# Routed experts computed on expert-sorted blocks of chosen rows instead of on every token

### What does this kernel compute?

```python
x = x + attn_a(ln(x))   # 16 heads, rotary, softmax over all keys, causal mask behind it
x = x + ffn(ln(x))
x = x + attn_b(ln(x))   # 16 heads, causal window of 256
x = x + ffn(ln(x))      # the same weights again

def ffn(xf):                                  # xf: S = 2048 rows x C = 1024
    shared = (silu(xf @ sg.T) * (xf @ su.T)) @ sd.T          # hidden 2048
    scores = sigmoid(xf @ router_w.T)                        # 16 experts
    # 2 of 4 groups are chosen, and among their experts the 4 best of each token
    w = scores[topk] / scores[topk].sum()
    combine = zeros(S, 16); combine[token, topk_idx] = w
    g = einsum('sc,ech->esh', xf, gate_w)                    # hidden 256 per expert
    u = einsum('sc,ech->esh', xf, up_w)
    hw = silu(g) * u * combine.T[:, :, None]
    return shared + einsum('esh,ehc->sc', hw, down_w)
```

### What does the change do?

The residual becomes tokens by features; LayerNorm takes its statistics on VectorE and transposes the normalised rows on TensorE. In a feed-forward stage each chosen pair of token and expert gets a slot in a list sorted by expert, in which every expert starts at a multiple of 128: 80 blocks of 128 rows hold any routing. GpSimd scatters the normalised rows to their slots in DRAM (`xs`, zeroed once at the start) with 64 indirect transfers of 128 rows; each block is then read transposed, multiplied by its own expert's gate, up and down weights, and its result stored in `ys`; at the end 64 indirect gathers fetch the rows of each token tile, and VectorE adds them with their weight. The weights of a block come by an indirect load into one of two buffers (`RW = 2`); where the block two before it had the same expert, the indices lie out of bounds and nothing is moved. The shared part runs in two halves of 1024 tokens: the first ahead of the blocks, with the ranking among its units, the gate and up of the second between the blocks, its down projection among the gathers. The barrier behind the casts is gone: each matrix waits for its own cast.

```diff
+    xs = nc.dram_tensor("xs", [NB * 128, H], BF16, kind="Internal").ap()
+    ys = nc.dram_tensor("ys", [NB * 128, H], F32, kind="Internal").ap()
...
+        k.dma("y", sb["cbf_sb"][:], ap["cbf"], "dcst")
+        cst_tok[0] = k.dma("y", sb["cf_sb"][:], ap["cf"], "dcst")
+        for t in range(NT):
+            xt[t] = k.dma("y", sb["x"][:, t * H:(t + 1) * H], ap["xin"][t], f"dx{t}")
-        if need_attn:
-            for n in scw:
-                k.dma("g", scw[n], ap[n].rearrange("a p c j -> a p (c j)"), "awcast")
-        if need_ffn:
-            k.dma("g", sc["sgsu"], ap["sgsu"], "fcst")
-            k.dma("g", sc["sd"], ap["sd"], "fcst")
-            for e2 in range(4):
-                k.dma("g", sc["expgu"][4 * e2:4 * e2 + 4], ap["expgu"][4 * e2:4 * e2 + 4], "fcst")
-            k.dma("g", sc["dwcc"], ap["dwcc"], "fcst")
...
+
+        tz = k.op("v", lambda e: e.memset(sb["zt"][:], 0.0), inc="vec")
+        for a_ in range(2):
+            zero_tok[0] = k.dma("y", xs[:, 512 * a_:512 * a_ + 512].rearrange("(b p) c -> p b c", p=128),
+                                sb["zt"][:].rearrange("p (b c) -> p b c", b=1).broadcast_to(
+                                    (128, NB, 512)), "dz", waits=[tz])
+        for n in AMATS:
+            k.dma("g", scw[n], ap[n].rearrange("a p c j -> a p (c j)"), f"awc_{n}")
+        k.dma("g", sc["sgsu"], ap["sgsu"], "fcs")
+        k.dma("g", sc["sd"], ap["sd"], "fcs")
+        for e2 in range(4):
+            k.dma("g", sc["wexp"][512 * e2:512 * e2 + 512], ap["wexp"][512 * e2:512 * e2 + 512], "fce")
...
+        for g in range(4):
+            for t in range(4 * g, 4 * g + 4):
+                agg.append(stats(t))
+            rst.append(rstd(g))
+        for t in range(NT):
+            sl = t if full else t % 2
+            dst = xn_tm[:, sl * H:(sl + 1) * H]
+            tn = k.op("v", lambda e, t=t, dst=dst: e.tensor_scalar(
+                dst, sb["x"][:, t * H:(t + 1) * H],
+                sb["lnmv"][:, 2 * t:2 * t + 1], sb["lnr"][:, t:t + 1],
+                ALU.subtract, ALU.mult),
+                waits=[rst[t // 4], None if full else cp[t % 2]], inc="vec")
+            toks["tm"].append(tn)
+            bnk = 4 + t % 2
+            pT = P[bnk].bitcast(BF16)
+            for cc in range(CC):
+                tt_ = k.mmw(bnk, lambda e, cc=cc, pT=pT, dst=dst: e.transpose(
+                    pT[:, cc * 128:cc * 128 + 128], dst[:, cc * 128:cc * 128 + 128], ident),
+                    waits=[tn, cst_tok[0]], start=(cc == 0), stop=(cc == CC - 1))
+            cp[t % 2] = tt_
+            fm = sb["xn"][:].rearrange("p (c s) -> p c s", c=CC)[:, :, t * 128:t * 128 + 128]
+            toks["fm"].append(k.prd("s", bnk, lambda e, fm=fm, pT=pT: e.copy(
+                fm, pT.rearrange("p (c s) -> p c s", c=CC))))
+        return toks
...
+        load_wo(range(4, 8), chunk_done_mm[CC - 1])
+        for t in range(NT):
+            for fh in range(2):
+                pp = (2 * t + fh) % 4
+                k.twait(k.takepr(pp) + wo_tok + [last_aout])
                 for dc in range(CC):
...
+                    k.mmw(pp, lambda e, dc=dc, t=t, fh=fh, pp=pp:
+                          e.matmul(P[pp][:], aout[:, dc * S + t * 128:dc * S + t * 128 + 128],
+                                   wo_t[dc][:, fh * 512:fh * 512 + 512],
                                    start=(dc == 0), stop=(dc == CC - 1)),
                           start=(dc == 0), stop=(dc == CC - 1), nowait=True)
...
+                xa = sb["x"][:, t * H + fh * 512:t * H + fh * 512 + 512]
+                xt[t] = k.prd("v", pp, lambda e, xa=xa, pp=pp: e.tensor_add(xa, xa, P[pp][:]))
...
+        f["U"] = ar("U", (128, NT * H), BF16)
+        uo = A[0] - NT * H * 2
+        f["sdb"] = ar_at("sdb", (128, 16 * 512), BF16, uo)
+        f["xsT"] = [ar_at(f"xsT{i}", (128, H), BF16, uo + 16384 + 2048 * i) for i in range(3)]
+        f["yst"] = [ar_at(f"yst{i}", (128, H), F32, uo + 16384 + 6144 + 4096 * i) for i in range(2)]
...
+        f["w"] = [ar(f"wx{i}", (128, 6144), BF16) for i in range(RW)]
+        wo = A[0] - RW * 12288
+        f["cg"] = [ar_at(f"cg{i}", (128, H), F32, wo + 4096 * i) for i in range(4)]
...
+        vop(lambda e: e.memset(f["ws"][:, 0:RW], 0.0))
+        vop(TT(f["ws"][:, RW:NB], f["eb"][:, RW:NB], f["eb"][:, 0:NB - RW], ALU.is_equal))
+        vop(lambda e: e.tensor_scalar_mul(f["ws"][:], f["ws"][:], 32.0))
+        vop(TT(f["eb"][:], f["eb"][:], f["ws"][:], ALU.add))
+        vop(lambda e: e.tensor_scalar(f["wi"][:], f["eb"][:], 128.0, sb["cf_sb"][:, 96:97],
+                                      ALU.mult, ALU.add))
...
+        def load_w(b):
+            wtok[b] = k.op("g", lambda e, b=b: e.indirect_dma_start(
+                f["w"][b % RW][:], None, sc["wexp"],
+                bass.IndirectOffsetOnAxis(f["wi"][:, b:b + 1], 0),
+                bounds_check=row_bound(e), oob_is_err=False),
+                waits=[wdone.get(b - RW), st["v"], cast_e], inc=f"we{b % RW}", n=16)
+
+        scat = {}
+
+        def scatter():
+            for t in range(NT):
+                for kk in range(4):
+                    scat["tok"] = k.op("g", lambda e, t=t, kk=kk: e.indirect_dma_start(
+                        xs, bass.IndirectOffsetOnAxis(f["sli"][:, 4 * t + kk:4 * t + kk + 1], 0),
+                        f["U"][:, t * H:(t + 1) * H], None),
+                        waits=[st["v"], ln["tm"][t], zero_tok[0]], inc="scat", n=16)
+            for b in range(RW):
+                load_w(b)
+        bg.append(scatter)
...
+        def load_sd(fh, wait):
+            return [k.dma("y", f["sdb"][:, j * 2048:(j + 1) * 2048], sc["sd"][fh * 4 + j], f"sd{j}",
+                          waits=[cast_s, sd_free[j], wait]) for j in range(4)]
...
+        for u in shared_units(0, [0, 1, 2, 3]):
+            u()
+            run_bg(3)
+        run_bg(len(bg))
+        down_half(0, [0, 1, 2, 3], scat["tok"], lambda: None)
...
+        def load_xs(b):
+            xtok[b] = k.op("y", lambda e, b=b: e.dma_start_transpose(
+                f["xsT"][b % 3][:].rearrange("p (c s) -> p c s", c=CC),
+                xs[b * 128:(b + 1) * 128, :]),
+                waits=[scat["tok"], adone.get(b - 3)], inc=f"xst{b % 3}", n=16)
...
+        def stage_a(b):
+            bnk = 3 + b % 2
+            w, xT = f["w"][b % RW], f["xsT"][b % 3]
+            for cc in range(CC):
+                adone[b] = k.mmw(bnk, lambda e, cc=cc: e.matmul(
+                    P[bnk], xT[:, cc * 128:cc * 128 + 128], w[:, cc * 512:cc * 512 + 512],
+                    start=(cc == 0), stop=(cc == CC - 1)),
+                    waits=[xtok[b], wtok[b]], start=(cc == 0), stop=(cc == CC - 1))
+            si = f["sib"][b % 2]
+            ts = k.prd("s", bnk, lambda e: e.activation(si[:], P[bnk][:, 0:256], AF.Silu),
+                       waits=[sib_free.get(b - 2)])
+            hb_tok[b] = k.prd("v", bnk, lambda e: e.tensor_mul(
+                f["hb"][b % 2][:], si[:], P[bnk][:, 256:512]), waits=[ts, hb_free.get(b - 2)])
+            sib_free[b] = hb_tok[b]
+
+        def stage_b(b):
+            pT = P[5].bitcast(BF16)
+            for j in range(2):
+                hb_free[b] = k.mmw(5, lambda e, j=j: e.transpose(
+                    pT[:, j * 128:j * 128 + 128], f["hb"][b % 2][:, j * 128:j * 128 + 128], ident),
+                    waits=[hb_tok[b]], start=(j == 0), stop=(j == 1))
+            hT_tok[b] = k.prd("s", 5, lambda e: e.copy(f["hT"][b % 2][:], pT[:, 0:256]),
+                              waits=[hT_free.get(b - 2)])
+
+        def stage_c(b):
+            w = f["w"][b % RW]
+            for fh in range(2):
+                for j in range(2):
+                    tk = k.mmw(6 + fh, lambda e, fh=fh, j=j: e.matmul(
+                        P[6 + fh], f["hT"][b % 2][:, j * 128:j * 128 + 128],
+                        w[:, 4096 + j * 1024 + fh * 512:4096 + j * 1024 + fh * 512 + 512],
+                        start=(j == 0), stop=(j == 1)),
+                        waits=[hT_tok[b]], start=(j == 0), stop=(j == 1))
+            hT_free[b] = tk
+            wdone[b] = tk
+            ty = k.prd2("v", (6, 7), lambda e: e.tensor_copy(f["yst"][b % 2][:], PPf[3][:]),
+                        waits=[yst_tok.get(b - 2)])
+            yst_tok[b] = k.dma("y", ys[b * 128:(b + 1) * 128, :], f["yst"][b % 2][:], f"yst{b % 2}",
+                               waits=[ty])
+            if b + RW < NB:
+                load_w(b + RW)
+
+        load_xs(0)
+        load_xs(1)
+        for b in range(NB + 1):
+            if b >= 1:
+                stage_b(b - 1)
+            if b < NB:
+                stage_a(b)
+                if b + 2 < NB:
+                    load_xs(b + 2)
+            while units and (n_units - len(units)) * NB < (b + 1) * n_units:
+                units.pop(0)()
+            if b >= 1:
+                stage_c(b - 1)
...
+        def combine(t, kk):
+            def go():
+                i = nth[0] % 4
+                nth[0] += 1
```

(228 more changed lines are left out.)

607 lines of the change are left out of this document (182 added, 425 removed).

### What did one profiled run look like?

How to read it: one execution, slowest core, us unless ns; L and a number is a source line. 1 busy time by engine, 2 the same in 40 slices (tenths; PEclk the granted TensorE clock), 3 DMA queues, 4 the chain that set the end, 5 groups by cost and what they waited for, 6 DMA issues and landing times.

```text
span 5834.7 us, 48984 instructions; the slowest of 8 cores (5815.4 to 5834.7 us)
## 1 busy us (share of the span) xinstructions
PE 3983.7 (68%) x17358; PEld 1572.3 (27%) x17616; DVE 1829.0 (31%) x2863; ACT 1220.0 (21%) x1496; POOL 10.0 (0%) x23
## 2 busy tenths in 40 slices
PE   0000477777777655898989894666765589898987
PEld 0000132222222122343434331222212234343433
DVE  0000544343334253212121215555555321212121
ACT  0000133444444521101010102333331110101010
POOL 0000000000000000000000000000000000000000
PEclk9999688888888877898999996888877889899998
DMA  9999000000000012343433330000001223233334
GB/s 132 123 111 122 0 19 10 1 10 10 10 3 1 1 34 65 109 122 112 134 112 134 119 130 6 6 12 6 8 1 34 72 105 137 102 133 117 135 113 165
DMA packets 73065, 404.65 MB, mean 69 GB/s; under 512 B 8416, under 2 KB 9056, under 8 KB 44416
## 3 DMA queue, kind: packets, MB, share of 16 engines
q1 hardware_dynamic: 70480, 342.72, 17.4%
q0 software_dynamic: 2352, 58.79, 9.1%
HBM read 451.87 MB, written 67.11 MB: 89 GB/s over the span
## 4 chain that ended last, share of the span: by engine, by line
PE 58%; DVE 17%; another core or an unknown queue 10%; issue 6%; ACT 6%; DMA 3%; DVEq 0%; POOL 0%; ACTq 0%; SPq 0%; POOLq 0%
PE PPa L1145 9%; PE PPb L1152 8%; PE P L1196 8%; ACT ebuf L741 4%; PE P L1185 4%; PE P L536 4%; PE P L791 3%; PE PPa L994 3%; PE PPb L1001 3%; DMA sgsu<-sgsu_bf 3%; DVE nacc L592 2%; PE P L641 2%; PE P L547 2%; DVE dinv L842 2%
## 5 line engine op out<-in xcount | busy, mean ns | idle before, releaser
L1145 PE MATMUL PPa<-xn,eg 128*128 128x512 bf16 x1968 | 576.5, 438 | 6.9 <-issue 3.1
L1152 PE MATMUL PPb<-xn,eg 128*128 128x512 bf16 x2044 | 519.9, 400 | 0.0
L741 ACT ACTIVATE ebuf<-PPa,bias_sb 128x1024 bf16<-128x1024 f32 x344 | 382.0, 1111 | 634.0 <-PE PPa L726 634.0
L1159 DVE TENSOR_TENSOR t2b<-silu_t,PPb 128x512 bf16<-128x512 bf16 x256 | 176.1, 688 | 929.8 <-PE PPb L1152 901.6
L1196 PE MATMUL P<-hh,dw 128*128 128x512 bf16 x2000 | 449.3, 379 | 2.4
L372 PE MATMUL PPa<-xn,ones_bf 128*128 128x512 bf16 x61 | 30.6, 502 | 592.3 <-ACT xn L364 592.3
L741 ACT ACTIVATE ebuf<-PPb,bias_sb 128x1024 bf16<-128x1024 f32 x344 | 381.6, 1109 | 102.9 <-PE PPb L726 93.3
L1157 ACT ACTIVATE silu_t<-PPa 128x512 bf16<-128x512 f32 x256 | 152.8, 597 | 1120.8 <-PE PPa L1145 1120.8
L536 PE MATMUL P<-xn,w 128*128 128x512 bf16 x972 | 268.4, 419 | 108.1 <-DVE nacc L592 34.0
L791 PE MATMUL P<-ebuf,zv 128*66 128x512 bf16 x480 | 206.1, 429 | 145.3 <-DVE aout L864 73.1
L1152 PEld LDWEIGHTS PPb<-xn,eg 128*128 128x128 bf16 x2048 | 215.2, 105 | 292.5 <-issue 90.1
(11 more groups left out here) (159 smaller groups left out, 4161.5 us busy)
## 6 DMA issues: line engine op xcount, KB each, us to landing
eg<-expgu_bf SPq DMA_DIRECT2D x128, 1024.0 KB, 5.1
sgsu<-sgsu_bf SPq DMA_DIRECT2D x128, 512.0 KB, 3.5
dw<-dwcc_bf SPq DMA_DIRECT2D x64, 1024.0 KB, 7.1
sd<-sd_bf SPq DMA_DIRECT2D x64, 512.0 KB, 4.5
expgu_bf<-expgu POOLq DMA_DIRECT2D x4, 4096.0 KB, 425.6
x<-xin SPq DMA_DIRECT2D x8, 1024.0 KB, 133.5
sgsu_bf<-sgsu POOLq DMA_DIRECT2D x1, 8192.0 KB, 293.2
dwcc_bf<-dwcc POOLq DMA_DIRECT2D x1, 8192.0 KB, 558.5
```

The source lines that it names most:

```text
L741: e.activation(dst, src, AF.Exp, bias=bias_ap[:, 0:1], scale=0.125),
L1145: e.matmul(P[pp][:], eg_sl[sl][:, (h2 * 8 + ccx) * 128:(h2 * 8 + ccx) * 128 + 128], sb["xn"][:, ccx * S + q0:ccx * S + q0 + QCA], start=(c ...
L1152: e.matmul(P[2 + pp][:], eg_sl[sl][:, 2048 + (h2 * 8 + ccx) * 128:2048 + (h2 * 8 + ccx) * 128 + 128], sb["xn"][:, ccx * S + q0:ccx * S + q ...
L1159: tm = k.prd("v", 2 + pp, lambda e, pp=pp: e.tensor_mul(t2b[pp][:], silu_t[pp][:], P[2 + pp][:]), waits=[ts, t2_free[pp]])
```

### How long did it take before?

| | before |
|---|---|
| time, median of 3 runs | 5840.01 us (5837.51 to 6044.46) |
| profiled execution, its own time | 5836.19 us |
| its span, slowest core | 5834.7 us (cores 5815.4 to 5834.7) |
| PE busy | 3983.7 us (68%) |
| DVE, ACT busy | 1829.0 us (31%), 1220.0 us (21%) |
| moved by DMA | 404.65 MB |
| granted TensorE clock, mean by core | 0.882 to 0.884 of full speed |

### What did the forecast say?

TensorE was taken to bound the kernel where the change acts. Up to 660 us saved less 510 us given back nets 150 us a stage, 300 in all; with 70 us charged at the start and a little from LayerNorm: 5620 us, range 5250 to 5960.

### Did it help?

Run time went up by 2.5%.

The changed kernel takes 5996.7 us in the median of 10 runs (5954.4 to 6050.5). Beside the kernel before in the same sessions the ratio is 1.0254, with a 95% interval of 1.0209 to 1.0299: 2.5% slower, where a gain of 4% had been forecast. The range ended at 5960 us. The profiled execution took 5971.9 us, its slowest core 5970.4 us. In some executions the cores of one die run at a lower clock than the others; in the undisturbed ones the changed kernel took 5961.4 us (median of six, 5954.4 to 5971.9) and the kernel before 5840.0, and the times of the experiments are medians of such executions too and are compared with these two.

A forecast was written before the change was run, and what follows sets the result against it.

The forecast's parts named there:

- the mechanism: Block loop of a feed-forward stage: a load is issued only when the block two before finishes, exposing its whole latency.
- the real loads: Block loop: about 32 expert weight loads of 1.5 MB, 7.7 to 10.6 us each, about 270 us a stage.
- The price per MB: Rate for the expert weight loads, taken from the profile before: 5.1 to 7.1 us per MB.
- the 48 skipped loads: Block loop: weight loads that move nothing, estimated at 1.5 us each, 70 us a stage.
- the clock: Block loop: 960 matmuls at 0.252 us, about 241 us; a clock drop in gaps only in the slower case.
- the scatter: Feed-forward stage: scattering 16 MB of rows costs 80 to 115 us, some 60 exposed through memory shared with down weights.
- the gather: Feed-forward stage: gathering 32 MB in fp32 costs 165 to 225 us, some 110 beyond the down projection.
- the start: Before the first attention: removing the barrier gains nothing; weights arrive near 700 us behind 20 MB of zeros, 70 us charged.
- a little: What the changed LayerNorm was forecast to give back; no size was stated.
- A gain of 150 us a stage: Each feed-forward stage: up to 660 us leave TensorE's path, 510 us given back, 300 us net in all.
- The way to end slower: Feed-forward stages: 2 us more for each of 208 indirect transfers, lower TensorE clock, some 6100 us; slower: 0.25.

### Why was the prediction wrong?

**The main cause.** The change takes out most of the matmuls of a stage, but in the loop that replaces them TensorE waits for the landing of each block's weights, which are requested only when they are already needed: 522 us of waits in a loop of 1024 us, and the work that is left runs at a lower clock between these gaps, which costs 164 us more. That is 686 us a stage. With the weight loads left out behind the second block, the loop took 338 us with a granted clock of 1.00, and the kernel 4616.8 us; with a third buffer, so that the loads were issued one block earlier, and half as many bytes again to load, it took 5209.6 us, against 5961.4 us for the change and 5840.0 us for the kernel before in comparable runs (over all runs 5996.7 and 5843.6 us).

**Right: the mechanism and the real loads.** It was forecast that the load's whole latency would be exposed and that 32 real loads of 1.5 MB would cost 270 us a stage. The trace has 31 waits of 9.41 us on average, 292 us. The price per MB from the dense kernel's weight loads (5.1 to 7.1 us) carried over to the total, but partly by luck: with every load skipped 4.71 us of wait a load stayed, so that the 1.5 MB themselves added only about 9.41 - 4.71 = 4.7 us, and the forecast had no fixed part.

**Wrong: the 48 skipped loads, sized at 1.5 us each, 70 us a stage.** They took 4.90 us, 230 us. This is the largest single mis-sized term, 160 us a stage. No row of the kernel before showed an indirect transfer, and the estimate had no basis in one. With every load behind the second block turned into a skipped one, 4.71 us of wait stayed per load and the kernel took 5660.3 us. From the start of GpSimd's instruction for one such load to the first matmul behind it took 4.05 us (2602.22 to 2606.27), of which the instruction itself was 0.99 us. The Trainium skill, page "DMA: Bandwidth & Descriptors", section "Anatomy of one DMA — SWDGE (gpsimd) path", puts the fixed part of a transfer issued by GpSimd at about 2.0 us and the moving part at bytes over 436 GB/s. By that an estimate for a skipped load is 2.0 us and for one of 1.5 MB 5.6 us; the trace has 4.05 and 8.12 us from issue to use, and these decide.

**Wrong: no charge for the clock in the sum.** The forecast priced the 960 matmuls that are left at 0.252 us each, the dense stage's price. Behind each gap, a short one of 4.9 us too, the next eight matmuls took about 3.57 us instead of 1.89 us. A single one lasts 0.63 us there and 0.38 us at the full clock, and so it is (3.57 - 0.63) / 7 = 0.42 us from one to the next instead of (1.89 - 0.38) / 7 = 0.216, which for 512 columns is the 1.2 GHz level instead of 2.4 GHz. The loop's granted clock was 0.74. With 20 useless matmuls put into the waiting time ahead of each block the kernel took 5812.5 us, 149 us less than without them. That the waits and not the number of matmuls had set the clock is shown by the run without loads, with the same matmuls at 1.00.

**Wrong by less: the scatter and the gather.** 60 us of the scatter were to be exposed, since the shared down weights are loaded into the memory that the scattered rows come from. In the changed kernel's chain of waits, in order of time (start, us, what), 104 us stand between the first shared half and the load of its down weights, which takes 6.5 us more:

```profile
2247.20 87.27 another core or an unknown queue
...
2334.85 16.52 another core or an unknown queue
...
2351.85 6.49 DMA sdb<-sd_bf
```

In these 104 us TensorE ran only the last 64 or so matmuls of the first shared half, some 14 us at the full clock. The second half of them in TensorE's timeline (start, us, operation, idle before and what ended it; "issue" is time in which it waited for nothing that the profile shows):

```profile
2256.76 3.31 PE L1145 MATMUL PP<-xn,sgb 128*128 128x512 bf16 x8 [3.04 <-issue]
2282.53 3.57 PE L1145 MATMUL PP<-xn,sgb 128*128 128x512 bf16 x8 [22.47 <-issue]
2308.81 1.01 PE L1145 MATMUL PP<-xn,sgb 128*128 128x512 bf16 x2 [22.70 <-issue]
2310.04 2.34 PE L1145 MATMUL PP<-xn,sgb 128*128 128x512 bf16 x5 [0.22 <-issue]
2335.40 3.24 PE L1145 MATMUL PP<-xn,sgb 128*128 128x512 bf16 x8 [23.02 <-issue]
```

The last four groups of eight work on one load of shared weights, and the first of them ran at 2256.76 us, so that late weights are not what the other three waited for. Their gaps of 22 to 23 us fall in the time of the scatter, whose rows moved from 2243 to 2324 us, and just behind it; the trace names nothing that ended them, and their cause stays open. The down weights were issued only at 2351.85 us, so that the forecast's reason, that shared memory, explains the delay up to 2324 us at most. The gather was nearer: from the end of the loop to the end of the stage it took 148 us, beside a down projection of 256 matmuls, some 55 us at the full clock; 110 us beyond the down projection were forecast, 93 came.

**Wrong, and in the other direction: the start.** It was forecast that without the barrier the attention's weights would still arrive late, near 700 us, behind 20 MB of zeros on the same queue, for a loss of 70 us. The order came out as forecast: the rows of x trailed beside the casts, the zeros came behind both, and the attention's first matmuls waited for weights. Only the rate of the zeros was off. The issues at the start of the changed kernel (out<-in, queue, operation, count, KB each, median us to landing):

```profile
xs<-zt SPq DMA_DIRECT2D x2, 10240.0 KB, 307.1
...
x<-xin SPq DMA_DIRECT2D x16, 512.0 KB, 325.4
...
aqm_bf<-aqm POOLq DMA_DIRECT2D x1, 2048.0 KB, 24.2
...
avT_bf<-avT POOLq DMA_DIRECT2D x1, 2048.0 KB, 102.8
```

The last wait before the first projection (TensorE's line, what it waited for, us, times, longest), and above it the loop's over both stages:

```profile
PE PP L1229 <- DMA wx<-wexp_bf,wi: 1034.4, 156, 12.4
...
PE PP L534 <- DMA w<-aqr_bf: 57.5, 1, 57.5
```

The first projection started at 647.9 us instead of 665.6. Once the casts were done, the zeros went fast: in the row of the 58 us behind the casts the transfers move 319 GB/s, 18.5 of the 20 MB, which brought the weights in at 648 us and not at 700:

```profile
574.00:632.00 58.00, 11.48 (x128) 9.13 (x128) 12.68 (x22) 15.32 (x18) 0.00 (x0) 0.67 1.09 319
```

LayerNorm, too, gave more than "a little": in the second attention the first projection came 41 us behind the start of the stage instead of 94 us, and its stage shrank by 87 us; the other 34 us were not traced.

**The sum.** A gain of 150 us a stage had been forecast; losses of 137 and 122 came, a miss of some 280 us a stage. The skipped loads make up 160 of it, the clock 129 (164 less the 960 x (0.252 - 0.216) = 35 that the dense price already held), the time at the scatter 37 (104 - 14 + 6.5 - 60) and the real loads 22, together 348; the gather gave back 17, and the new LayerNorm at the head of the stage 11 (44 us to the first shared matmul instead of 55). That is 320; the other some 40 us, in which the stage did better than these terms, were not traced. The way to end slower that the forecast itself named, 2 us more for each indirect transfer and a lower clock, some 6100 us, is the one that came, though not in its sizes: a skipped load cost 3.4 us more than forecast and a real one 1 us more, while the 64 scatters (80 us of moving rows) and the 64 gathers (148 us to the end of the stage) took no longer than their bytes had been priced. Two us on all 208 transfers would by themselves have been 416 us a stage. The cost of a skipped load had no row in the profile before; the clock had a sign that was not used: 0.80 in the second attention, with its gaps, against 0.91 in the dense feed-forward stages.

### What carries over to other kernels?

A buffer count says nothing of how early a load starts: look at which instruction releases the buffer and how much work stands between that and the first use; here it was one pair of transposes, and moving one call ahead of another unit of work was worth 299 us. A transfer that is made conditional by out-of-bounds indices still costs its latency wherever someone waits for it, here 4.7 to 4.9 us. When work is cut, price what is left at the clock that the new gaps will leave, not at the clock of the dense stage.

### What was not expected of the hardware?

- Useless matmuls in waiting time made the kernel faster: 1600 more of them in each loop, and 5812.5 instead of 5961.4 us, since the gate matmuls behind them took 467 instead of 606 ns.
- Beside the same casts the rows of x arrived at half the former rate when cut from 8 KB to 4 KB: before, 8.4 MB had landed after 273.5 us; after, the tiles landed some 33 to 44 us apart, 0.5 MB each, and the last ones only after 560 us, when the casts were done. The casts themselves kept their pace (the fifth landed after 102.8 us, before after 110.1), and the zeros, which stand behind x on the same queue, did not move before 570 us. The Trainium skill, page "DMA: Bandwidth & Descriptors", section "SWDGE vs HWDGE vs iDMA", says that inside a DMA engine the queues of the two kinds of issue take turns and that a switch happens only at packet boundaries; the halved rate at halved rows agrees with that.
